# State-space layer of an eight-part network: decays from running sums read back over all partitions, y laid out channel by token, gate projected through the ring

## What was changed

The running sums of each chunk, which the setup already computed, are kept instead of their exponential, transposed, written to a tensor in device memory (cum_rows), and read back each step as 16 rows spread over all 128 partitions (1 MB written to SBUF). ScalarE forms the decays from them: 16 times Relu(cum[s] - row) and then Exp(-x). Y comes out channel by token: each head is a matmul whose weights are its 64 columns of xch, written to one half of the partitions of PSUM; the carried part is a matmul of the head's state with C times exp(row), added in PSUM. The transposes back, the multiplication by the decay and that by norm_w fall away (norm_w is folded into the output weights, once a turn, on ScalarE). The sum of squares comes from three additions on GpSimd and one matmul with a vector of ones. The gate is projected for two chunks at once, as weights channel by token, in the ring of two banks.

```diff
+RING = UNITS + PAIRS * GATES
+
+CONV_SLOTS = ((1, 1, 1), (1, 1, 1), (1, 1, 1), (1, 0, 0), (0, 1, 1), (1, 1, 1), (1, 1, 1), (1, 1, 0))
+GATE_SLOTS = ((0, 1, 1), (0, 1, 1), (0, 1, 1), (0, 1, 1), (0, 1, 1), (0, 2, 0), (0, 0, 2), (0, 1, 1))
 CARRIED = BATCH * (CHUNKS - 1)
...
+    def part(t, g):
+        return t[bass.ds(g, 1)].rearrange("a p n -> (a p) n")
+
+    def next_rows(g, s):
+        sp.wait_ge(c.gap_step, 2 * (g * STEPS + s + 1))
+        after = g if s < STEPS - 1 else g + 1
+        z = (s + 1) % STEPS
+        src = c.cum_rows[bass.ds(after, 1), z * SHG:(z + 1) * SHG, :].rearrange("a h t -> (a h t)")
+        sp.dma_start(c.rows, src.partition_broadcast(P)).then_inc(c.rows_in, 16)
+
...
+    def project(g, unit, use, parity):
+
+        kind, v = unit
         pe.wait_ge(c.ring_free, use + 1)
...
+            for k in range(HB):
+                ins = pe.matmul(c.PS[:, 3 + parity, :], c.w_ch[:, k, ct * P:(ct + 1) * P],
+                                c.XT[:, k, b * SEQ:(b + 1) * SEQ], start=(k == 0), stop=(k == HB - 1))
+        else:
+            pair, i = divmod(v, GATES)
+            if v == 0:
+                pe.wait_ge(c.gatew_in, (g + 1) * 16)
+            for h in range(2):
+                ct = 2 * i + h
+                for k in range(HB):
+                    ins = pe.matmul(c.PS[:, 3 + parity, h * PAIR:(h + 1) * PAIR], c.w_gate[:, k, ct * P:(ct + 1) * P],
+                                    c.XT[:, k, pair * PAIR:(pair + 1) * PAIR], start=(k == 0), stop=(k == HB - 1))
         ins.then_inc(c.ring_full, 1)
...
-    def out_t(g, s):
-
-        pe.wait_ge(c.yv_ready, g * STEPS + s + 1)
...
-            pe.wait_ge(c.st_free, g * CARRIED + s // CHUNKS * (CHUNKS - 1) + s % CHUNKS + 1)
+    def out_p(g, s):
+
+        n = g * STEPS + s
...
+        pe.wait_ge(c.yv_ready, n + 1)
+        pe.wait_ge(c.op_free, n + 1)
         for k in range(SCT):
-            ins = pe.transpose(YPf[:, k * P:(k + 1) * P], c.yv[:, k * P:(k + 1) * P], c.ident)
-        ins.then_inc(c.yt_full, 1)
...
-            ins = pe.matmul(c.PS[:, 7, :], c.yt[:, k, :], c.w_op[:, k, :], start=(k == 0), stop=(k == SCT - 1))
+            ins = pe.matmul(c.PS[:, 7, :], c.yv[:, k * P:(k + 1) * P], c.w_op[:, k, :], start=(k == 0), stop=(k == SCT - 1))
         ins.then_inc(c.op_full, 1)
...
+    def squares(g, s):
+
+        pe.wait_ge(c.sqs_ready, g * STEPS + s + 1)
+        pe.matmul(c.PS[:, 2, 2 * P:2 * P + 1], spent_gate(c, s), c.ones[:, 0:1], start=True, stop=True).then_inc(c.ssq_full, 1)
+
...
-            if s > 0 and z != 1:
-                pe.wait_ge(c.carry_free, g * CARRIED + b * (CHUNKS - 1) + max(z - 1, 0))
-            if z == 1:
-                pe.wait_ge(c.gate_free, n)
+            else:
+                pe.wait_ge(c.st_free, carried)
             for k in range(SCT):
                 ins = pe.transpose(XPf[:, k * P:(k + 1) * P], hbc[:, k, tok], c.ident)
             ins.then_inc(c.xt_full, 1)
...
+            pe.wait_ge(c.msq_ready, n + (2 if s == 0 else 1))
+            if z < CHUNKS - 1:
+                pe.transpose(c.PS[:, 2, 0:P], hbc[:, SCT, tok], c.ident)
...
-            units(early[s])
-            if s > 0:
-                out_t(g, s - 1)
-
-            pe.wait_ge(c.seg_ready, n + 1)
-            for q in range(QUARTS):
-                if q == 2:
-                    if s == 0:
-                        pe.wait_ge(c.gatew_in, (g + 1) * 16)
-                    pe.wait_ge(c.xt_free, n + 1)
-                    for h in range(2):
-                        for k in range(HB):
-                            ins = pe.matmul(XP[:, h, :], c.XT[:, k, s * P:(s + 1) * P],
-                                            c.w_gate[:, k, h * 512:(h + 1) * 512], start=(k == 0), stop=(k == HB - 1))
-                    ins.then_inc(c.gate_full, 1)
-                r = place[s, q, "exponents"]
-                pe.wait_ge(c.ring_free, ring_at(g, r) + 1)
-                for j in range(3):
-                    ins = pe.matmul(c.PS[:, 3 + r % 2, :], c.after_b, flat(c.seg[j][:, 4 * q:4 * q + 4, :]), start=(j == 0),
-                                    stop=(j == 2))
-                ins.then_inc(c.ring_full, 1)
+            units(slots[s][0])
             if s > 0:
                 out_p(g, s - 1)
-            if s < STEPS - 1:
-                units(late[s])
-
-            if s > 0:
-                pe.wait_ge(c.yt_free, n)
+                pe.wait_ge(c.cbm_ready, n + 1)
+                if z < CHUNKS - 1:
+                    pe.wait_ge(c.btok_ready, carried + 1)
+                squares(g, s - 1)
+            units(slots[s][1])
+
             pe.wait_ge(c.xch_ready, n + 1)
-            for h in range(SHG):
-                if h % 4 == 0:
-                    pe.wait_ge(c.m_ready, n * QUARTS + h // 4 + 1)
-                ins = pe.matmul(YPf[:, h * SPD:(h + 1) * SPD], c.lm[:, h // 4, h % 4 * P:(h % 4 + 1) * P],
-                                c.xch[:, h * SPD:(h + 1) * SPD], start=True, stop=True)
+            if z > 0:
+                pe.wait_ge(c.cx_ready, carried)
+            for q in range(QUARTS):
+                pe.wait_ge(c.m_ready, n * QUARTS + q + 1)
+                for i in range(2):
+                    pair = 2 * q + i
+                    out = c.PS[:, 5 + pair // 4, pair % 4 * P:(pair % 4 + 1) * P]
+                    for m in range(2):
+                        h = 2 * pair + m
+                        ins = pe.matmul(out[m * SPD:(m + 1) * SPD, :], c.xch[:, h * SPD:(h + 1) * SPD],
+                                        c.lm[:, q, h % 4 * P:(h % 4 + 1) * P], start=True, stop=(z == 0))
+                    if z > 0:
+                        for m in range(2):
+                            h = 2 * pair + m
+                            ins = pe.matmul(out[m * SPD:(m + 1) * SPD, :], c.state[:, h * SPD:(h + 1) * SPD],
+                                            c.cx[:, h * P:(h + 1) * P], start=False, stop=True)
             ins.then_inc(c.yd_full, 1)
 
...
+            if z < CHUNKS - 1:
+                pe.wait_ge(c.dsx_ready, carried + 1)
+                if s == 0:
+                    pe.wait_ge(c.btok_ready, carried + 1)
                 for h in range(2):
-                    ins = pe.matmul(XP[:, h, :], hbc[:, SCT + 1, tok], c.state[:, h * 512:(h + 1) * 512],
-                                    start=True, stop=True)
-                ins.then_inc(c.carry_full, 1)
-
...
-                pe.wait_ge(c.dsx_ready, carried + 1)
-                for h in range(2):
-                    ins = pe.matmul(YP[:, h, :], c.btok, c.dsx[:, h * 512:(h + 1) * 512], start=True, stop=True)
+                    ins = pe.matmul(XP[:, h, :], c.btok, c.dsx[:, h * 512:(h + 1) * 512], start=True, stop=True)
                 ins.then_inc(c.st_full, 1)
-        units(late[STEPS - 1])
-        out_t(g, STEPS - 1)
+            units(slots[s][2])
         out_p(g, STEPS - 1)
+        squares(g, STEPS - 1)
 
     for v in range(SCH):
...
+    def gate(g, v, use, parity):
+        pair, i = divmod(v, GATES)
+        act.wait_ge(c.ring_full, use + 1)
+        act.activation(c.gsil[pair % 2][:, 2 * i:2 * i + 2, :], c.PS[:, 3 + parity, :].rearrange("p (c n) -> p c n", c=2),
+                       ACT.Silu).then_inc(c.ring_free, 1)
+
+    def mean_square(g, s):
+        act.wait_ge(c.ssq_full, g * STEPS + s + 1)
+        act.activation(c.msq, c.PS[:, 2, 2 * P:2 * P + 1], ACT.Identity, bias=c.eps[:, 0:1], scale=1.0 / SGC)\
+            .then_inc(c.msq_ready, 1)
...
+            carried = g * CARRIED + b * (CHUNKS - 1) + z
+            act.activation(c.cum_now[:, s % 2, :], c.cum[:, bass.ds(g, 1), s, :].rearrange("p a h -> p (a h)"), ACT.Copy)\
+                .then_inc(c.gap_step, 1)
+            act.wait_ge(c.gap_step, 2 * n + 1)
+            act.wait_ge(c.rows_in, (n + 1) * 16)
+            if s > 0:
+                act.wait_ge(c.yd_full, n)
+            if z > 0:
+                act.activation(c.cx, c.rows, ACT.Exp).then_inc(c.cx_exp, 1)
+            for h in range(SHG):
+                ins = act.activation(c.lm[:, h // 4, h % 4 * P:(h % 4 + 1) * P], c.rows[:, h * P:(h + 1) * P], ACT.Relu,
+                                     bias=c.cum_now[:, s % 2, h:h + 1], scale=-1.0)
+            ins.then_inc(c.gap_step, 1)
+            act.wait_ge(c.gap_step, 2 * n + 2)
             for q in range(QUARTS):
-                r = place[s, q, "exponents"]
-                act.wait_ge(c.ring_full, ring_at(g, r) + 1)
-                if s > 0:
-                    act.wait_ge(c.yd_full, n)
-                act.activation(c.lm[:, q, :], c.PS[:, 3 + r % 2, :], ACT.Exp).then_inc(c.ring_free, 1)
-
-            act.wait_ge(c.gate_full, n + 1)
+                act.activation(c.lm[:, q, :], c.lm[:, q, :], ACT.Exp, scale=-1.0).then_inc(c.lm_exp, 1)
+            if z < CHUNKS - 1:
+                act.wait_ge(c.cbm_ready, n + 1)
+                if z > 0:
+                    act.wait_ge(c.st_full, carried)
```

(172 more changed lines are left out.)

223 lines of the change are left out of this document (99 added, 124 removed).

## The computation

```python
# x: 2 sequences x 512 tokens x 512; 128 heads of 64 channels in 8 groups; chunks of 128 tokens
gate, xBC, dt = split(x @ in_proj_w.T)
hBC = silu(causal_conv4(xBC) + conv_b);  hs, Bm, Cm = split(hBC)       # Bm, Cm: 128 wide, one per group
dt = clip(softplus(dt + dt_bias), 0, 100);  A = -exp(A_log)
xch = (hs * dt[..., None]).reshape(b, nc, CHUNK, H, P)
A_cum = jnp.cumsum(A_dt, axis=-1)                                      # inside a chunk
L = jnp.exp(_segsum(A_dt))                                             # exp(cum[l] - cum[s]), s <= l
Y_diag = jnp.einsum('bzlhn,bzshn,bhzls,bzshp->bzlhp', Cc, Bc, L, xch)
states = jnp.einsum('bzlhn,bhzl,bzlhp->bzhpn', Bc, decay_states, xch)  # carried over the chunks
Y_off = jnp.einsum('bzlhn,bzhpn,bhzl->bzlhp', Cc, prev, jnp.exp(A_cum))
Y = (Y_diag + Y_off).reshape(b, s, H, P) + hs * D[None, None, :, None]
g = y * jax.nn.silu(gate)
gg = g / sqrt(mean(g*g over a group's 1024 channels) + EPS)
out = (gg * norm_w) @ out_proj_w.T
```

## Baseline

| | |
|---|---|
| time, median of 3 runs | 5006.51 us (4967.39 to 5029.32) |
| profiled execution: own time, span | 5043.64 us, 5041.8 us |
| busy share of the span | PE 81%, VectorE 60%, ScalarE 35%, GpSimd 23% |
| costliest group on GpSimd | L562, 739.1 us |
| costliest groups on PE | L347 570.6 us, L367 474.4 us, L413 460.5 us |

### One profiled run, no edit

One profiled execution on the slowest core, in us unless ns is written; L12 is line 12 of the kernel. 1 busy time (PEld: TensorE's weight loads), 2 busy tenths in 40 slices (PEclk: granted clock), 3 DMA queues, 4 the chain that ended last, 5 costly groups with the idle time before them and its releaser, 6 DMA issues.

```text
span 5041.8 us, 48294 instructions
## 1 busy us (share of the span) xinstructions
PE 4093.7 (81%) x16598; PEld 2120.3 (42%) x16598; DVE 3008.6 (60%) x5401; ACT 1777.6 (35%) x3420; POOL 1175.3 (23%) x551
## 2 busy tenths in 40 slices
PE   6998989989899998989799689565564345796999
PEld 3454545445444444545422244333332123343774
DVE  4655656566565655656401334799899996435872
ACT  3333323333332333333200410577774373122331
POOL 2334334334332433434211000000007900001000
PEclk8999999999999999999867779666676567898999
DMA  1000000000000000000000000000001100102220
GB/s 77 22 17 18 22 34 22 22 13 20 34 22 34 21 17 18 22 34 1 26 0 29 34 0 6 8 5 5 5 5 63 59 1 34 62 1 43 40 49 17
DMA packets 48071, 121.40 MB, mean 24 GB/s; under 512 B 25260, under 2 KB 34352, under 8 KB 40760
## 3 DMA queue, kind: packets, MB, share of 16 engines
q1 hardware_dynamic: 47800, 117.98, 7.4%
HBM read 112.20 MB, written 5.24 MB: 23 GB/s over the span
## 4 chain that ended last, share of the span: by engine, by line
PE 65%; DVE 24%; issue 5%; ACT 4%; DMA 1%; SPq 1%; DVEq 0%; POOL 0%; ACTq 0%; POOLq 0%
PE PS L367 9%; PE PS L413 9%; PE PS L347 8%; PE PS L433 3%; PE PS L419 3%; PE PS L1956 3%; DVE big L650 2%; DVE big L1775 2%; DVE big L1718 2%; PE PS L441 2%; DVE big L1682 2%; DVE big L1711 2%; PE PS L1943 2%; PE PS L785 2%; PE PS L1434 1%
## 5 line engine op out<-in xcount | busy, mean ns | idle before, releaser
L562 POOL TENSOR_TENSOR big<-big 128x2048 bf16<-128x2048 f32 x192 | 739.1, 3874 | 747.3 <-PE PS L419 683.8
L650 DVE SCALAR_TENSOR_TENSOR big<-big 128x512 f32<-128x512 f32 x480 | 415.7, 870 | 324.8 <-ACT big L495 313.4
L347 PE MATMUL PS<-big 128*128 128x512 f32 x1280 | 570.6, 595 | 3.9 <-DVEq L617 3.6
L683 DVE TENSOR_TENSOR big<-big 128x512 f32<-128x512 f32 x256 | 357.1, 1427 | 270.0 <-ACT big L527 270.0
L367 PE MATMUL PS<-big 128*128 128x512 f32 x1024 | 474.4, 617 | 30.5 <-DVE big L634 30.5
L1558 ACT ACTIVATE big<-big 128x512 bf16<-128x512 f32 (+1 forms) x640 | 418.1, 660 | 147.6 <-DVE big L1702 136.8
L413 PE MATMUL PS<-big 128*128 128x512 f32 x1024 | 460.5, 603 | 0.0
L347 PEld LDWEIGHTS PS<-big 128*128 128x128 f32 x1280 | 238.6, 190 | 288.1 <-issue 283.8
L140 POOL TENSOR_TENSOR big<-big 128x1 f32<-128x1 f32 x64 | 46.5, 727 | 1248.0 <-DVE big L135 1248.0
L367 PEld LDWEIGHTS PS<-big 128*128 128x128 f32 x1024 | 201.7, 198 | 270.7 <-issue 230.1
L413 PEld LDWEIGHTS PS<-big 128*128 128x128 f32 x1024 | 199.8, 195 | 233.8 <-issue 223.3
(11 more groups left out here) (353 smaller groups left out, 7157.7 us busy)
## 6 DMA issues: line engine op xcount, KB each, us to landing
big<-in_t_w SPq DMA_DIRECT2D x24, 1024.0 KB, 4.8
big<-in_chw SPq DMA_DIRECT2D x8, 2560.0 KB, 8.9
big<-in_gatew SPq DMA_DIRECT2D x8, 2048.0 KB, 8.0
big<-in_opw SPq DMA_DIRECT2D x8, 2048.0 KB, 8.3
big<-m_q_parts SPq DMA_DIRECT2D x64, 128.0 KB, 4.9
m_q_parts<-big SPq DMA_DIRECT2D x8, 384.0 KB, 2.4
big<-in_x SPq DMA_DIRECT2D x1, 2048.0 KB, 7.8
big<-in_e_up SPq DMA_DIRECT2D x1, 2048.0 KB, 8.3
```

Source lines behind the costliest of these rows:

```text
L347: ins = pe.matmul(c.PS[:, 3 + parity, :], c.w_ch[:, k, ct * P:(ct + 1) * P], c.XT[:, k, b * SEQ:(b + 1) * SEQ], start=(k == 0), stop=(k == ...
L562: ins = pool.tensor_tensor(c.seg[j], repeat(c.upto, SHG), spread(ad, P), ALU.mult)
L650: ins = dve.scalar_tensor_tensor(c.cacc[:, v % 2, :], c.pre[:, v % 2, j:j + SEQ], c.convw[:, ct * SK + j:ct * SK + j + 1], c.cacc[:, v % 2 ...
L683: dve.tensor_tensor(lm, lm, repeat(c.cbm, 4), ALU.mult).then_inc(c.m_ready, 1)
```

## Measured

The edit saved 7.8% of the run time.

The changed kernel takes 4607.9 us (median of 10 runs, 4596.06 to 4624.91) against 4997.48 us before (10 runs): 0.9224 of the time, 95% interval 0.9193 to 0.9254.

The account below looks back on a forecast made before the run. The prediction took TensorE (PE) to bound the layer: about 180 us less PE work and 60 us less of gaps, in all 240 us, turn 5006 into about 4765 us, range 4640 to 4890.

Parts of the forecast that it names:

- PE bounds the layer: In a 300 us stretch inside the layer PE is busy 274.5 us, so its work and 25.5 us of gaps count.
- What leaves PE: exponents, transposes back, the old carried product: Exponent matmuls (205.1 us), transposes back (70.5) and old carried product (93.1) go off PE, together 368.7 us.
- The price of Y: Y on PE at 0.115 us an instruction: Y_diag stays at 235 us, the carried part becomes 177 us.
- its better way: Y's two column halves run side by side: up to 200 us more off PE, perhaps 100 left by the ScalarE row.
- The reason given for that price: Y's 0.115 us an instruction was said to be the price of the weights more than of the columns.
- 180 us off PE: Net loss of work on PE over the layer, with Y repriced and squares adding about 12 us: about 180 us.
- left at the same columns: Gate, projections and output on PE keep their columns; no change in their time was counted.
- Gaps shrink by 60 us: PE's gaps, about 205 us over eight turns, lose 60 us: old waits go, new ones come at each turn's end.
- The row over ScalarE mostly hides behind PE: ScalarE gains 285 us of Relus; some 10 us at each step's start mostly hide behind about 25 us of PE work.
- The forecast's way to no gain at all: The ScalarE row from last Y to next outlasts PE's work, 38 us a step or more; time stays about 5010 us.

## Afterwards

### Why the prediction was wrong: it priced Y without the two halves side by side

The main cause of the gain beyond the forecast is that Y's matmuls, whose outputs go to two halves of the partitions, run two at a time. With all of them in one half, at the same count and sizes, the kernel took 4773.0 us (0.9593 of before); with both halves it takes 4607.9 us (0.9224). The forecast of 4765 us was close to the time of the kernel without this, and so were its terms: with one half, PE's work fell by 20 us a turn and its gaps by 9, where 22.5 and 7.5 were forecast.

- **PE bounds the layer.** Right, with a limit. Putting the work of the exponent matmuls back on PE alone added 19.1 us of work a turn and 14.2 us of time, 114 us in the layer. The ratio to before rose from 0.922 to 0.940 (0.927 to 0.954), which is about 90 us. The rest of the added work was taken up by smaller gaps.
- **What leaves PE: exponents, transposes back, the old carried product.** Right: those groups are gone from the trace.
- **The price of Y: the step that failed.** The forecast took 0.115 us an instruction, which 64 moving columns had cost against 128 columns of weights, and kept it for 128 moving columns against 64 columns of weights, one instruction after another. It counted 235 us for Y_diag and 177 for the carried part, 412 in all. A step with a carried part takes 3.66 us for its 64 instructions, and one without takes 1.91 us for its 32, so 48 and 16 of them make about 206 us. With one half alone each instruction takes 0.11 us, and with both alternating 0.057. The term was double, and the 206 us too many are more than the 150 us by which the forecast fell short. The forecast had named this as its better way, up to 200 us off PE of which perhaps 100 show; it showed about 165 us by the medians and 185 by the ratios.
- **The reason given for that price.** It was said to be the price of the weights more than of the columns. In one half an instruction with half the columns of weights and twice the moving ones still took 0.11 us, and one with 64 columns of weights and 256 moving took 0.215 us, as with 128 of weights. So with 64 columns of weights the price went with the moving columns. That 0.115 us carried over to one half alone was luck.
- **It is the halves, not the narrower weights.** Gate matmuls cut into two of 64 columns of weights started four instructions in 0.8 us where one half came in a row and eight where the halves alternated; the alternating form took 4590 us and the other 4656 us, one run each, and 252.6 against 260.6 us a turn. The Trainium skill, page "TensorEngine Tiling (Array Packing)", section "Key Properties", says that different tiles can load weights and multiply in parallel; its section "Theoretical Speedup" gives up to 2 times for a dimension of 64 or less. The traces agree: 3.66 us against 7.16 us for the same 64 instructions.
- **Order matters little for Y.** Issued half by half (four matmuls of one half, then four of the other), a step's Y took 4.5 us and the kernel 4626.5 us, since PE starts instructions of the other half ahead of older ones of this half. The Trainium skill, page "TensorE: Matmul & The Clock Gate", section "The mechanism", says that matmuls start and end strictly in program order. Here the measurement decides otherwise for the starts: with the gate matmuls cut and each half in a row, two Y instructions started at 1219.18 us, and three gate instructions that stand before them in the program at 1219.39 and 1219.83 us. The order of the ends is not shown.
- **What of PE's work the price of Y leaves over.** The forecast took 180 us off PE; with 206 more it would be 386, and the traces show 346. Most of the 40 us lies in the projections, which the forecast rightly left at the same columns: 613.0 us where 570.6 were. In the new kernel 92 of their 1280 instructions took 0.6 us or more from start to start, where most take 0.43, which makes 36 us, and each of the 92 follows an idle stretch of PE before the matmul for the squares. Once a turn PE idles 4.45 us there, and the eight projection instructions behind it take 5.38 us instead of 3.68, in a stretch with a granted clock of 0.78.
- **Gaps shrink by 60 us.** The size was near, 25.0 to 16.4 us a turn or 69 us in the layer by the traces, but by luck. The forecast named 45.6 and 38.2 us of waits that go. Gone as well is one it did not name: PE stood idle for 72.8 us before the matmuls that update the state, until VectorE had read Y out of PSUM; in the new kernel this wait is 0. And a new one of 87.5 us came that it did not name either (the next point).
- **GpSimd's load, which the forecast did not weigh.** With GpSimd's load in the old kernel cut by two thirds and PE's work unchanged, the time fell to 0.9926 (0.9887 to 0.9965), about 37 us, and VectorE's taps of the convolution ran in 757 ns instead of 870. The new kernel keeps little of that: its taps take 836 ns. But VectorE's multiplication of the decays by C·B, of which 56 of 256 operations took 4.06 us in both forms of the old kernel, 188 us too much in all, each beside a GpSimd operation, never takes more than 0.91 us in the new one. What that is worth was not tested; since the halves alone account for 165 to 185 us, it is not needed for the 150 us beyond the forecast.
- **The row over ScalarE mostly hides behind PE.** Wrong. With four Relus instead of sixteen the kernel took 4474.7 us, ratio 0.8965, about 130 us less. The Relus fell from 305.9 to 163.1 us over the layer, 143 us, and nine tenths of it showed. The forecast set 10 us of ScalarE against 25 us of other work on PE up to the next Y. But PE meets ScalarE sooner: the matmul for the squares, in the middle of the step, waits for the copy of B (L573), which ScalarE makes only after the Relus and exponentials. PE idled 87.5 us there in the layer, and 20.2 us with four Relus; the slower projections behind these stretches come on top. The new kernel is bound by PE and by this row together. The forecast's way to no gain at all, a step of 38 us set by this row, did not come: a step takes 31.5 us.

The group of the squares in the trace after (busy, mean ns | idle before, releasers), and then with four Relus:

```profile
L405 PE MATMUL PS<-big 128*128 128x1 f32 x128 | 22.8, 248 | 87.5 <-ACT big L573 77.5 <-issue 10.0
```
```profile
L405 PE MATMUL PS<-big 128*128 128x1 f32 x128 | 20.4, 228 | 20.2 <-ACT big L573 18.0 <-issue 2.0
```

### What to carry to other kernels

Before costing a matmul from a row of the old kernel, look at where its output goes: two f32 matmuls of 64 output channels each, to different halves of the partitions, together cost about what one costs, best when they alternate. After such a change ask again what bounds, and look for the first place where the busiest engine waits for the other row, not only the last: here 16 small ScalarE operations a step, which the forecast hid behind PE, cost 130 us. A cost that is taken away from the busiest engine comes back in time only in part; here 114 of 153 us by the turns, about 90 by the ratios. And look behind a mean: 1427 ns was 0.69 us for most operations and 4.06 us for the rest.

### What the runs showed of the hardware

- Two f32 matmuls with 64 columns of weights each, written to different halves of the partitions, ran side by side: 0.057 us an instruction where the halves alternate, 0.070 us in groups of eight instructions of one half, 0.11 us all in one half (128 moving columns).
- A granted clock below full follows gaps and makes them dearer. Before, once a turn, PE was busy for 1.95 of 6 us, and the output matmuls after it (16 instructions) took 9.97 us instead of the 6.88 of other steps in the chain of waits:

```profile
1293.00:1299.00 6.00, 1.95 (x11) 1.13 (x9) 4.79 (x6) 3.90 (x7) 1.48 (x2) 0.92 0.00 0
1299.00:1309.00 10.00, 9.89 (x17) 4.26 (x18) 0.06 (x1) 0.00 (x0) 10.00 (x3) 0.71 0.02 4
```

  A clock of 0.71 over a stretch is a mixture of 2.4 and 1.2 GHz. In the run with four Relus, which closed most gaps, the mean was 1.00 and the same PE work took 5.7 us less a turn.
- A GpSimd operation can hold a VectorE one: a VectorE multiplication of 128x512 that takes 0.69 us took 4.06 us in 56 of 256 cases, each beside a GpSimd operation of about 4 us (L562), and ended 0.55 us after that one.
- Splitting f32 matmuls of 128 columns of weights into two of 64, in turns, was free as far as one run shows: 4096 instructions in place of 2048 for the gate, 252.6 us a turn against 252.0.
